# A graph network layer: eight narrow source matmuls, gathers and scatters four by four, node weights loaded later

## The chip, the cores and the metric

The kernel runs on one core of a Trainium2 chip. The metric is the device time of one execution in microseconds. All engines are named as in the profile: PE does matmuls, DVE, ACT and POOL work on elements, SP issues most DMAs, and POOL issues the indirect ones.

## The reference

50000 nodes with 160 features each (64 scalars, 32 vectors of 3), 50000 edges, sorted by one end. All is float32.

```
h = relu(layernorm(x))
s, v = h[dst][:, :64], h[dst][:, 64:]            # per edge, the far node's features
m0 = s@Wm_ss*dist + (v.r)@Wm_vv + s@Lm_s         # messages, scaled by constants
m1 = (s@Wm_sv)*r + (v@Wm_vs)*dist + v@Lm_v
agg = segment_sum(concat(m0, m1), src)           # per node: a0 (64), a1 (32 x 3)
u0 = einsum(nu,nv,uvw->nw; xs, a0, Wu_ss) + einsum(nui,nvi,uvw->nw; xv, a1, Wu_vv) + xs@Lu_s
u1 = einsum(nu,nvi,uvw->nwi; xs, a1, Wu_sv) + einsum(nui,nv,uvw->nwi; xv, a0, Wu_vs) + xv@Lu_v
out = x + h + concat(u0, u1)
```

## The kernel before

There are two stages, one program after the other, each over 100 tiles of 500 (125 partitions of 4).

**Edge stage** (`edges`). Tile n is in several places at once. POOL gathers the rows of `x` for the edges of tile n+2 into `xg` with four indirect DMAs (L337), one for each of the four edges that a partition holds, and scatters the summed messages of tile n-3 with four indirect DMAs that add into `agg` in HBM (L352). DVE and ACT normalize (`scales`, `relu`), PE turns the tile and multiplies it by the weights (`products`, L624 to L627), DVE scales and adds the messages (`messages`), and PE sums the messages of equal nodes within the tile with a matrix of equal keys (`sums`, L638). ACT copies that sum from PSUM into one of two `total` buffers (L560), once the scatter of two tiles before has landed. DVE makes the indices `to_i` (L448), so that each node of a tile is named once. Two tiles can hold the same node, so a tile's first scatter waits until all scatters of the tile before have landed. POOL's order is written out by hand: for each half, two gathers and then two scatters:

```
for half in range(2):
    if not (isinstance(n, int) and n + 2 >= ET):
        gather(n + 2, (v + 2) % NX, half)
    if not (isinstance(n, int) and n < 3):
        scatter(n - 3, 1 - u, half)
```

Before the first scatter `agg` is cleared by 25 large DMAs from POOL (L124). SP loads the indices, the nodes' own rows `xn` (for the transposed copies `h_scalars` and `h_vectors` that the node stage reads) and, in its round 1, the weights of the node stage (L118, eight loads); DVE waits for these in its round 1 and scales them (`scale_node_weights`, L136 to L139).

**Node stage** (`nodes`). The two einsums of a tile are cut into 20 chunks, in four groups of five: two "vv", one "ss", two "svs". A chunk is a product on DVE (L1036) of something that lies in the four banks of the PSUM tensor `ring` with node features in SBUF; PE multiplies the product by weights and adds it up in `U0`, `U1`. For "vv" and "ss" ACT copies the sums into the ring (L976). For "svs" PE makes the content of two banks itself: `sources` (L1074) multiplies `s_a` (rows 0 to 63) and `s_b` (rows 64 to 127) by a 128-column block of `w_u`, one matmul for each, into one bank each. `FREED` says after which product the banks are free. POOL makes more products `G` (L911) and adds parts of the "vv" products (L919 to L926). PE's order is by hand: sources of chunk n+3 or n+2 at fixed places, then the accumulation of chunk n (L1098 for "svs", with other quarters "riding" along, L1146; L1114 for the rest), then what the tables `G_AFTER`, `V_AFTER`, `W_AFTER` put after chunk n. After chunk `BACK` (0) the last tile's result is turned back (L1160, L1161), DVE adds it to `X` after chunk `FINISH` (4, L1042), after chunk `TURN` PE turns the next tile's sums (L1062, L1064), and at `TAKE_SUMS` ACT copies them to `st`, from where they go through HBM into the layouts of the next tile.

Of the kernel before, what the change touches and what calls it, by code (L numbers as in the profile page):

```python
# [15 lines left out]
SUB = 4  # L16
T = R * SUB
# [141 lines left out]
def edges(nc, ctx, N, ET, x, x_t, src_col, src_row, dst_col, attr_t, consts, agg, hs, hv, ident, edge_w, prepared):  # L159
# [85 lines left out]
    def is0(n):  # L245
        return isinstance(n, int) and n == 0
# [21 lines left out]
    def _(sp):  # L268
# [32 lines left out]
        def body(n, v):  # L301
            u = v % 2
            if not (isinstance(n, int) and n + 3 >= ET):
                load_dst(n + 3, (v + 3) % NX)
            if not (isinstance(n, int) and n + 1 >= ET):
                load_nodes(n + 1, 1 - u)
            if runs(n):
                load(n, u)
            if isinstance(n, int) and n == 1:
                load_node_weights(sp)  # L310
            if runs(n - 2):
                store_turned(n - 2, u)
# [11 lines left out]
    @block.gpsimd  # L324
    def _(pool):
        def started():

            pool.sem_inc(passed, 1)

        def gather(n, v, half):  # L330
            if half == 0:
                pool.wait_ge(dst_in[v], (n - v) * (16 // NX) + 16)
                if not (isinstance(n, int) and n < NX):
                    pool.wait_ge(h_ready, n - (NX - 1))
                started()
            for a in (2 * half, 2 * half + 1):
                pool.indirect_dma_start(xg[v][:, a, :], None, x,  # L337
                                        bass.IndirectOffsetOnAxis(ap=dst_i[v][:, a:a + 1], axis=0))\
                    .then_inc(gathered[v], 16)

        def scatter(n, u, half):

            if half == 0:
                pool.wait_ge(total_ready, n + 1)
                pool.wait_ge(index_ready, n + 1)
                if is0(n):
                    table_clear(pool)
                else:
                    pool.wait_ge(added, n * 16 * SUB)
            started()  # L350
            for a in (2 * half, 2 * half + 1):
                pool.indirect_dma_start(agg, bass.IndirectOffsetOnAxis(ap=to_i[u][:, a:a + 1], axis=0),  # L352
                                        total[u][:, a, 0:D], None, compute_op=ALU.add)\
                    .then_inc(added, 16)

        for n in range(2):
            for half in range(2):
                gather(n, n, half)

        def body(n, v):  # L360
            u = v % 2
            if isinstance(n, int) and n < 2:
                clear_some(pool, n * pieces // 2, (n + 1) * pieces // 2)
            for half in range(2):
                if not (isinstance(n, int) and n + 2 >= ET):
                    gather(n + 2, (v + 2) % NX, half)
                if not (isinstance(n, int) and n < 3):
                    scatter(n - 3, 1 - u, half)

        for n in range(2 * NX):  # L370
            body(n, n % NX)
        with pool.Fori(2, ET // NX - 1) as i:
            for v in range(NX):
                body(i * NX + v, v)
        for n in range(ET - NX, ET + 3):
            body(n, n % NX)
        pool.wait_ge(added, ET * 16 * SUB)

    @block.vector
    def _(dve):  # L380
# [106 lines left out]
        def body(n, v):  # L487
            u = v % 2
            if runs(n - 2):
                messages(n - 2, u, 0)  # L490
            if runs(n):
                scales(n, v)
            if runs(n - 2):
                count(n - 2, u)
                messages(n - 2, u, 1)
            if runs(n - 3):
                index(n - 3, 1 - u)
            if runs(n):
                scales_end(n, u)
            if runs(n - 1):  # L500
                keys(n - 1, 1 - u)
            if isinstance(n, int) and n == 1:
                scale_node_weights(dve)

        rounds(dve, body)
# [154 lines left out]
def nodes(nc, ctx, NT, x_t, agg_t, out_t, hs_rows, hv_rows, bs, bv, ident, w_ss, w_vv, w_u, sum_w, lin,  # L660
# [92 lines left out]

    order_g = ["g", "g", "v", "g", "g", "g", "v", "g", "g", "g", "v", "g", "g", "g", "v", "g"]

    G_AFTER = [1, 2, 4, 5, 7, 9, 10, 12, 13, 14, 16, 18]
    V_AFTER = [3, 8, 13, 19]
    TWO_PARTS = [2, 3]
    W_AFTER = {2: 11, 3: 18}
# [23 lines left out]

        return max(m for m, (k, j0) in enumerate(chunks_g) if k == n)

    TURN = 6
    DOUBLE = {13: [0], 14: [1, 2], 18: [3], 19: [4]}
    TAKE_SUMS = 9
    BACK, FINISH = 0, 4

    def tiles(eng, body):
# [9 lines left out]
    def is0(t):  # L801
        return isinstance(t, int) and t == 0
# [252 lines left out]
    def _(pe):  # L1055
# [11 lines left out]
        def sources(t, u, n):  # L1067

            k = chunks[n][1]
            if not (is0(t) and n < 3):  # L1070
                pe.wait_ge(made, t * NCH + n - FREED[n % GROUP] + 1)
            first = BANKS[n % GROUP][0]
            for side, frm in enumerate((s_a[u][0:S, 0, :], s_b[u][S:2 * S, :])):
                ins = nc.tensor.matmul(ring[:, first + side, 0:T], w_u[S * side:S * side + S, 128 * k:128 * k + 128],  # L1074
                                       frm, start=True, stop=True).then_inc(source_ready, 1)

        plan = [("lin", 0, 0)]
        at_chunk = {}
# [85 lines left out]
        def body(t, u, last):  # L1164
            pe.wait_ge(h_ready, (t + 1) * COPIES)
            pe.wait_ge(s_in[u], (t - u) * 16 + 32)
            sources(t, u, 3)
            if not is0(t):
                pe.wait_ge(u0_out, t)
# [115 lines left out]
```

## Time and profile before

| | us |
|---|---|
| median of 3 runs | 6274.24 |
| lowest, highest | 6262.13, 6291.66 |
| the profiled execution's own time | 6301.39 |
| its span, first to last instruction | 6299.3 |
| DVE busy in the span | 5628.6 (89%) |
| PE busy | 5759.1 (91%), mean granted clock 0.966 |
| POOL busy | 5483.4 (87%) |
| ACT busy | 2602.4 (41%) |

Busy time is an average over two stages with different limits, so it has to be read by stage. The granted clock is a share of PE's full speed. POOL's busy time counts the issuing of indirect DMAs, not their landing.

### The profile page before, as it was taken

Reading aid. Unit: us, or ns where it says so; the run is one execution under the profiler, and the core shown is the slowest. Engines: PE = TensorE matmul, PEld = TensorE weight load, DVE = VectorE, ACT = ScalarE, POOL = GpSimd, SP = SyncE. Lnnn points to the kernel's source line nnn. Section 1 sums busy time; section 2 is a strip of 40 time slices with the busy share of each in tenths; the row PEclk is TensorE's granted clock in tenths of the full one; section 3 lists DMA queues with packets and bytes.
Section 4 is the critical chain, followed back from the end, with each engine's and each line's share of the span. In section 5 each row is a group of like instructions: output and inputs, shape, how many; then the busy total and the mean of one; then the engine's idle time right before and its main releaser. Section 6 shows DMA issues by size and latency. Waiting matters only on the chain.

```text
span 6299.3 us, 124983 instructions
## 1 busy us (share of the span) xinstructions
PE 5759.1 (91%) x41800; PEld 2777.4 (44%) x41800; DVE 5628.6 (89%) x8428; ACT 2602.4 (41%) x4301; POOL 5483.4 (87%) x2629
## 2 busy tenths in 40 slices
PE   4888888888859999999999999999999999999999
PEld 4888887878842323333332333323233333323232
DVE  4777776767649999999999999999999999999999
ACT  3555554555523333343434333333333333333333
POOL 4777777777759999999999999999999999999998
PEclk7999998898979999999999999999999999999999
DMA  7555544444457777777777777777777777777775
GB/s 274 98 93 94 96 91 90 90 88 90 91 96 171 167 172 167 175 165 173 168 167 173 166 175 165 174 167 168 173 166 175 166 174 166 169 172 165 175 166 119
DMA packets 521256, 943.14 MB, mean 150 GB/s; under 512 B 232204, under 2 KB 395388, under 8 KB 504972
## 3 DMA queue, kind: packets, MB, share of 16 engines
q1 hardware_dynamic: 319100, 843.97, 57.4%
q0 software_dynamic: 202000, 97.69, 9.1%
q14 instruction: 132, 1.08, 0.1%
q8 instruction: 24, 0.39, 0.0%
HBM read 745.55 MB, written 194.52 MB: 149 GB/s over the span
## 4 chain that ended last, share of the span: by engine, by line
DVE 25%; PE 24%; issue 20%; ACT 1%; DVEq 1%; DMA 0%; SPq 0%; ACTq 0%
DVE P L1036 18%; PE U L1098 8%; PE U L1114 7%; DVE VP L1036 6%; PE ring L1074 3%; PE prep L1160 2%; PE U L1103 2%; PE prep L1161 1%; ACT u L1003 1%; DVEq L1027 0%; DMA v_more<-sum_vectors 0%; DVEq L1012 0%; DVEq L1014 0%; PE U L1146 0%; DMA A<-agg 0%
## 5 line engine op out<-in xcount | busy, mean ns | idle before, releaser
L911 POOL TENSOR_TENSOR G<-s_a,s_more 128x1000 f32<-128x1000 f32 x1200 | 2778.6, 2347 | 34.0 <-DMA s_more<-sum_scalars 34.0
L1036 DVE TENSOR_TENSOR P<-ring,v_ba 128x3000 f32<-128x3000 f32 x800 | 2586.0, 3274 | 36.9 <-PE ring L1074 36.9
L1098 PE MATMUL U<-P,sum_w 128*32 128x500 f32 x9600 | 1472.3, 585 | 129.9 <-DVE P L1036 121.0
L1146 PE MATMUL U<-VP,w_vv 128*32 128x500 f32 x3200 | 1462.5, 584 | 0.0
L1036 DVE TENSOR_TENSOR VP<-ring,v_ba 128x2000 f32<-128x2000 f32 (+1 forms) x800 | 1335.5, 1711 | 61.1 <-ACT ring L976 61.1
L1114 PE MATMUL U<-G,w_ss 128*32 128x500 f32 x9600 | 1243.3, 586 | 0.0
L352 POOL DMA_INDIRECT agg<-total,to_i x400 | 813.7, 2034 | 319.1 <-DMA agg<-total,to_i 184.9
L976 ACT ACTIVATE ring<-v_more 128x1000 f32<-128x1000 f32 x600 | 480.1, 800 | 1252.3 <-DVE P L1036 1240.3
L1074 PE MATMUL ring<-s_a,w_u 64*128 64x500 f32 x1600 | 882.8, 632 | 21.8 <-DVE VP L1036 21.8
L1074 PE MATMUL ring<-s_b,w_u 64*128 64x500 f32 x1600 | 882.8, 632 | 0.0
L1098 PEld LDWEIGHTS U<-P,sum_w 128*32 128x32 f32 x9600 | 356.3, 109 | 1141.7 <-issue 647.0
L638 PE MATMUL acc<-msg,same 125*125 125x164 f32 x3200 | 784.5, 400 | 0.9 <-ACT total L560 0.9
L638 PEld LDWEIGHTS acc<-msg,same 125*125 125x125 f32 x3200 | 753.0, 324 | 1.1 <-issue 1.1
L337 POOL DMA_INDIRECT xg<-x,dst_i x400 | 509.2, 1273 | 180.6 <-issue 123.9
L922 POOL TENSOR_TENSOR VP<-VP 128x1000 f32<-128x1000 f32 x200 | 465.2, 2326 | 150.6 <-DVE VP L1036 150.6
L1114 PEld LDWEIGHTS U<-G,w_ss 128*32 128x32 f32 x9600 | 286.0, 109 | 676.6 <-issue 667.7
L624 PE MATMUL lin<-edge_w,turned 128*125 128x256 f32 x800 | 303.4, 465 | 282.2 <-DVE msg L460 282.0
L919 POOL TENSOR_TENSOR VP<-VP 128x1000 f32<-128x1000 f32 x200 | 466.6, 2333 | 100.6 <-DVE VP L1036 100.6
L1074 PEld LDWEIGHTS ring<-s_a,w_u 64*128 64x128 f32 x1600 | 235.6, 185 | 616.4 <-DVE VP L1036 325.7
L926 POOL TENSOR_TENSOR VP<-VP 128x1000 f32<-128x1000 f32 x200 | 464.4, 2322 | 15.7
L1036 DVE TENSOR_TENSOR P<-ring,s_a 128x1000 f32<-128x1000 f32 x400 | 476.0, 1190 | 0.0
L976 ACT ACTIVATE ring<-v_ba 128x1000 f32<-128x1000 f32 x200 | 160.0, 800 | 672.0 <-DVE P L1036 667.9
(79 smaller groups left out, 7516.3 us busy)
## 6 DMA issues: line engine op xcount, KB each, us to landing
v_more<-sum_vectors SPq DMA_DIRECT2D x400, 562.5 KB, 9.1
s_a<-h_scalars SPq DMA_DIRECT2D x100, 1000.0 KB, 9.8
v_ba<-h_vectors SPq DMA_DIRECT2D x200, 375.0 KB, 5.2
v_ba<-sum_vectors SPq DMA_DIRECT2D x400, 187.5 KB, 5.1
s_more<-sum_scalars SPq DMA_DIRECT2D x600, 125.0 KB, 5.8
sum_vectors<-st SPq DMA_DIRECT2D x600, 62.5 KB, 1.7
agg<-zeros POOLq DMA_DIRECT2D x25, 1262.5 KB, 41.0
xn<-x SPq DMA_DIRECT2D x100, 312.5 KB
```

The source lines that it names most:

```text
L337: pool.indirect_dma_start(xg[v][:, a, :], None, x, bass.IndirectOffsetOnAxis(ap=dst_i[v][:, a:a + 1], axis=0))\
L352: pool.indirect_dma_start(agg, bass.IndirectOffsetOnAxis(ap=to_i[u][:, a:a + 1], axis=0), total[u][:, a, 0:D], None, compute_op=ALU.add)\
L638: ins = nc.tensor.matmul(acc[0:R, a, 0:D + SUB], same[u][:, b, a:T:SUB], msg[u][:, b, :], start=(b == 0), stop=(b == SUB - 1))
L911: nc.gpsimd.tensor_tensor(G[g % NB][:, :, :], s_a[u][:, j0:j0 + JG, :], s_more[:, k - 1, :].unsqueeze(1).broadcast_to((128, JG, T)), ALU.m ...
L919: nc.gpsimd.tensor_tensor(vp[:, 0, :, :], vp[:, 0, :, :], vp[:, 1, :, :], ALU.add)\
L922: nc.gpsimd.tensor_tensor(vp[:, 0, :, :], vp[:, 0, :, :], vp[:, 1, :, :], ALU.add)\
L976: nc.scalar.activation(banks(n), frm, ACT.Copy).then_inc(copied, 1)
L1036: nc.vector.tensor_tensor(out, banks(n).unsqueeze(2).broadcast_to((128, end - first, repeats, T)), b, ALU.mult).then_inc(made, 1)
L1074: ins = nc.tensor.matmul(ring[:, first + side, 0:T], w_u[S * side:S * side + S, 128 * k:128 * k + 128], frm, start=True, stop=True).then_i ...
L1098: return nc.tensor.matmul(to, w, moving, start=False, stop=(at == stops[g] and end))
L1114: ins = nc.tensor.matmul(to, w[:, V * half:V * half + V], p[:, m, :], start=(at == first_u0 and m == 1), stop=(at == stops[m % 2] and m >= ...
L1146: ins = nc.tensor.matmul(to, w[:, V * half:V * half + V], moving, start=(n == first_ride and not half), stop=(n == last_ride))
```

## The change

1. `gather` and `scatter` lose their halves: POOL issues the four gathers of tile n+2, then the four scatters of tile n-3.
2. SP loads the node weights in round 5 instead of 1, and DVE scales them in round 7 instead of 1.
3. `sources` makes eight matmuls of 64 rows and 32 columns (a quarter of the columns for each side, the sides in turn) instead of two of 128 columns. Each of the last two counts in `source_ready`, as each of the two did. Its wait for the banks is followed by an increment of a semaphore, and so is the wait at the tile's start.
4. In PE's and ACT's order: the third and fourth G product come after chunks 5 and 6 instead of 4 and 5, the turn of the sums after chunk 7 instead of 6, and ACT's copy of them at 10 instead of 9.

```
             if runs(n):
                 load(n, u)
-            if isinstance(n, int) and n == 1:
+            if isinstance(n, int) and n == NX + 1:
                 load_node_weights(sp)
...
-        def gather(n, v, half):
-            if half == 0:
-                pool.wait_ge(dst_in[v], (n - v) * (16 // NX) + 16)
-                if not (isinstance(n, int) and n < NX):
-                    pool.wait_ge(h_ready, n - (NX - 1))
-                started()
-            for a in (2 * half, 2 * half + 1):
+        def gather(n, v):
+            pool.wait_ge(dst_in[v], (n - v) * (16 // NX) + 16)
+            if not (isinstance(n, int) and n < NX):
+                pool.wait_ge(h_ready, n - (NX - 1))
+            started()
+            for a in range(SUB):
                 pool.indirect_dma_start(xg[v][:, a, :], None, x,
...
-        def scatter(n, u, half):
-
-            if half == 0:
-                pool.wait_ge(total_ready, n + 1)
-                pool.wait_ge(index_ready, n + 1)
-                if is0(n):
-                    table_clear(pool)
-                else:
-                    pool.wait_ge(added, n * 16 * SUB)
+        def scatter(n, u):
+
+            pool.wait_ge(total_ready, n + 1)
+            pool.wait_ge(index_ready, n + 1)
+            if is0(n):
+                table_clear(pool)
+            else:
+                pool.wait_ge(added, n * 16 * SUB)
             started()
-            for a in (2 * half, 2 * half + 1):
+            for a in range(SUB):
                 pool.indirect_dma_start(agg, bass.IndirectOffsetOnAxis(ap=to_i[u][:, a:a + 1], axis=0),
...
-            for half in range(2):
-                if not (isinstance(n, int) and n + 2 >= ET):
-                    gather(n + 2, (v + 2) % NX, half)
-                if not (isinstance(n, int) and n < 3):
-                    scatter(n - 3, 1 - u, half)
+            if not (isinstance(n, int) and n + 2 >= ET):
+                gather(n + 2, (v + 2) % NX)
+            if not (isinstance(n, int) and n < 3):
+                scatter(n - 3, 1 - u)
...
-            if isinstance(n, int) and n == 1:
+            if isinstance(n, int) and n == 2 * NX - 1:
                 scale_node_weights(dve)
...
-    G_AFTER = [1, 2, 4, 5, 7, 9, 10, 12, 13, 14, 16, 18]
+    G_AFTER = [1, 2, 5, 6, 7, 9, 10, 12, 13, 14, 16, 18]
...
-    TURN = 6
+    TURN = 7
     DOUBLE = {13: [0], 14: [1, 2], 18: [3], 19: [4]}
-    TAKE_SUMS = 9
+    TAKE_SUMS = 10
...
                 pe.wait_ge(made, t * NCH + n - FREED[n % GROUP] + 1)
+                pe.sem_inc(passed_pe, 1)
             first = BANKS[n % GROUP][0]
-            for side, frm in enumerate((s_a[u][0:S, 0, :], s_b[u][S:2 * S, :])):
-                ins = nc.tensor.matmul(ring[:, first + side, 0:T], w_u[S * side:S * side + S, 128 * k:128 * k + 128],
-                                       frm, start=True, stop=True).then_inc(source_ready, 1)
+            for q in range(0, 128, V):
+                for side, frm in enumerate((s_a[u][0:S, 0, :], s_b[u][S:2 * S, :])):
+                    ins = nc.tensor.matmul(ring[q:q + V, first + side, 0:T],
+                                           w_u[S * side:S * side + S, 128 * k + q:128 * k + q + V],
+                                           frm, start=True, stop=True)
+                    if q == 128 - V:
+                        ins.then_inc(source_ready, 1)
...
             pe.wait_ge(s_in[u], (t - u) * 16 + 32)
+            pe.sem_inc(passed_pe, 1)
```

What this moves is easiest seen in the engines' orders. POOL's, from the clearing of the table (`agg<-zeros`) on, before; `xg<-x,dst_i` are gathers, `agg<-total,to_i` scatters:

```order
L124 DMA agg<-zeros 128x2525 x13
L337 DMA xg<-x,dst_i 125x160 x10
L352 DMA agg<-total,to_i 50500x160 x2
L337 DMA xg<-x,dst_i 125x160 x2
L352 DMA agg<-total,to_i 50500x160 x2
```

And now:

```order
L124 DMA agg<-zeros 128x2525 x13
L336 DMA xg<-x,dst_i 125x160 x12
L350 DMA agg<-total,to_i 50500x160 x4
L336 DMA xg<-x,dst_i 125x160 x4
L350 DMA agg<-total,to_i 50500x160 x4
```

Between the last scatter of one tile and the first of the next stood two gathers, and four stand there now; tile 5's gathers are all ahead of tile 0's scatters.

PE's, from the end of chunk 4 on in the first tile of the node stage, before; `ring` are sources, `G` POOL's products, `prep<-ident,A` is the turn of the sums:

```order
L1146 MATMUL U<-VP,w_vv 32x500
L1114 MATMUL U<-G,w_ss 32x500 [waits made_g]
L1114 MATMUL U<-G,w_ss 32x500 x3
L1074 MATMUL ring<-s_a,w_u 128x500 [waits made]
L1074 MATMUL ring<-s_b,w_u 128x500
L1114 MATMUL U<-G,w_ss 32x500 [waits made_g]
L1114 MATMUL U<-G,w_ss 32x500 x3
L1062 MATMUL prep<-ident,A 128x125 [waits a_in]
L1062 MATMUL prep<-ident,A 128x125 x3
L1064 MATMUL prep<-ident,A 32x125 x4
L1074 MATMUL ring<-s_a,w_u 128x500 [waits made]
L1074 MATMUL ring<-s_b,w_u 128x500
```

And now:

```order
L1147 MATMUL U<-VP,w_vv 32x500
L1072 MATMUL ring<-s_a,w_u 32x500 [waits made]
L1072 MATMUL ring<-s_b,w_u 32x500
L1072 MATMUL ring<-s_a,w_u 32x500
L1072 MATMUL ring<-s_b,w_u 32x500
L1072 MATMUL ring<-s_a,w_u 32x500
L1072 MATMUL ring<-s_b,w_u 32x500
L1072 MATMUL ring<-s_a,w_u 32x500
L1072 MATMUL ring<-s_b,w_u 32x500
L1115 MATMUL U<-G,w_ss 32x500 [waits made_g]
L1115 MATMUL U<-G,w_ss 32x500 x3
L1115 MATMUL U<-G,w_ss 32x500 [waits made_g]
```

The sources of chunk 8 stood behind a G product and stand now right behind chunk 4; those of chunk 9 follow two G products, and the turn comes after them.

## Rows read from the trace of the kernel before

**Rows 1.** Windows: per engine busy us (x), then PEclk, DMA share, GB/s

```profile
core 0: us, PE busy (x) PEld busy (x) DVE busy (x) ACT busy (x) POOL busy (x), PEclk, DMA share, GB/s
16.00:101.00 85.00, 11.64 (x48) 9.99 (x48) 13.07 (x61) 13.81 (x33) 27.76 (x37) 0.59 1.01 407
121.00:1763.00 1642.00, 1422.14 (x7654) 1360.87 (x7653) 1187.92 (x6008) 863.92 (x2109) 1251.74 (x757) 0.91 0.49 92
1926.00:6253.00 4327.00, 4177.98 (x33128) 1322.23 (x33124) 4290.63 (x2059) 1664.95 (x2058) 4064.01 (x1764) 1.00 0.74 169
```

**Rows 2.** Timeline of POOL, edge stage: start us, us, engine, line, xcount [idle before]

```profile
1000.68 2.00 POOL L352 DMA_INDIRECT agg<-total,to_i  x1 [0.30 <-issue]
...
1004.55 1.25 POOL L337 DMA_INDIRECT xg<-x,dst_i  x1 [0.30 <-issue]
1009.56 2.02 POOL L352 DMA_INDIRECT agg<-total,to_i  x1 [3.77 <-DMA agg<-total,to_i]
...
1025.96 2.02 POOL L352 DMA_INDIRECT agg<-total,to_i  x1 [1.00 <-DMA agg<-total,to_i]
```

**Rows 3.** Groups of POOL, 121 to 1763 us: busy us, mean ns, idle before

```profile
L352 POOL DMA_INDIRECT agg<-total,to_i x379 | 771.7, 2036 | 289.6 <-DMA agg<-total,to_i 172.3 <-issue 92.9 <-DVE to_i L448 15.3
L337 POOL DMA_INDIRECT xg<-x,dst_i x378 | 481.8, 1275 | 115.2 <-issue 114.9 <-ACT hg L523 0.3
```

**Rows 4.** Timeline of POOL: first scatter of tile 0 and of tile 94

```profile
121.80 2.08 POOL L352 DMA_INDIRECT agg<-total,to_i  x1 [15.34 <-DVE to_i L448]
...
1754.91 2.02 POOL L352 DMA_INDIRECT agg<-total,to_i  x1 [4.26 <-ACT total L560]
```

**Rows 5.** Timeline of POOL after the last gather: scatters four in a row

```profile
1791.62 1.98 POOL L352 DMA_INDIRECT agg<-total,to_i  x1 [0.30 <-issue]
1797.78 1.98 POOL L352 DMA_INDIRECT agg<-total,to_i  x1 [4.18 <-DMA agg<-total,to_i]
```

**Rows 6.** Timeline of POOL: waits over 3.45 us, first and last of 21

```profile
867.73 2.02 POOL L352 DMA_INDIRECT agg<-total,to_i  x1 [4.31 <-DMA agg<-total,to_i]
...
1718.67 2.02 POOL L352 DMA_INDIRECT agg<-total,to_i  x1 [3.66 <-DMA agg<-total,to_i]
```

**Rows 7.** Timeline of DVE, start of the edge stage

```profile
93.74 0.45 DVE L136 SCALAR_TENSOR_TENSOR lin<-lin,lin_eye 64x64 f32<-64x64 f32 x2 [67.64 <-DMA back_v<-const_back_v]
...
111.88 1.00 DVE L393 BATCH_NORM_STATS2 stats<-xn 125x6 f32<-125x160 f32 x4
```

**Rows 8.** DMA issues, 35 to 40 us: xcount, median us to landing

```profile
xg<-x,dst_i POOLq DMA_INDIRECT x3, 66.3
```

**Rows 9.** Waits of DVE, node stage: us in total, times, longest us

```profile
DVE P L1036 <- PE ring L1074: 36.9, 99, 0.5
```

**Rows 10.** Timeline of DVE, node stage

```profile
4007.16 6.47 DVE L1036 TENSOR_TENSOR P<-ring,v_ba 128x3000 f32<-128x3000 f32 x2 [0.37 <-PE ring L1074]
```

**Rows 11.** Timeline of PE, same stretch

```profile
4005.03 1.02 PE L1114 MATMUL U<-G,w_ss 128*32 128x500 f32 x8
4005.98 0.68 PE L1074 MATMUL ring<-s_a,w_u 64*128 64x500 f32 x1
...
4006.50 0.58 PE L1074 MATMUL ring<-s_a,w_u 64*128 64x500 f32 x1
...
4007.02 1.04 PE L1114 MATMUL U<-G,w_ss 128*32 128x500 f32 x8
```

**Rows 12.** Timeline of PE: matmuls of 64 rows and 32 columns

```profile
4039.17 0.61 PE L1103 MATMUL U<-s_a,lin 64*32 64x500 f32 x2 [0.24 <-ACT u L1003]
4039.18 0.62 PE L1106 MATMUL U<-v_ba,lin 64*32 64x500 f32 x3
4039.59 0.61 PE L1103 MATMUL U<-s_a,lin 64*32 64x500 f32 x2
```

**Rows 13.** Timeline of PE: short matmuls, two passes each

```profile
4041.56 0.33 PE L1161 MATMUL prep<-back_s,u 128*125 128x64 f32 x2
4041.72 0.49 PE L1160 MATMUL prep<-back_v,u 128*125 128x160 f32 x2
```

More of the change, by code:

```diff
@@ L356, in _ @@
         for n in range(2):
-            for half in range(2):
-                gather(n, n, half)
+            gather(n, n)
         def body(n, v):
@@ L363, in body @@
                 clear_some(pool, n * pieces // 2, (n + 1) * pieces // 2)
-            for half in range(2):
-                if not (isinstance(n, int) and n + 2 >= ET):
-                    gather(n + 2, (v + 2) % NX, half)
-                if not (isinstance(n, int) and n < 3):
-                    scatter(n - 3, 1 - u, half)
+            if not (isinstance(n, int) and n + 2 >= ET):
+                gather(n + 2, (v + 2) % NX)
+            if not (isinstance(n, int) and n < 3):
+                scatter(n - 3, 1 - u)
         for n in range(2 * NX):
```

## The prediction

> **What bounds the kernel now.** I read the windows first, because they show that the kernel is two programs in a row. Between 121 and 1763 us, the steady part of the edge stage, POOL is busy for 1251.74 us of 1642, PE for 1422.14 at a granted clock of 0.91, DVE for 1187.92: nobody is full. Between 1926 and 6253 us, the node stage, DVE is busy for 4290.63 us of 4327 and PE for 4177.98 at a clock of 1.00 [rows 1]. So the node stage is DVE's, and the edge stage has to be read from its waits.
>
> The timeline of POOL gives the edge stage away. A scatter waits until every scatter of the tile before has landed. The last scatter of a tile is issued by 1002.68 us, two gathers follow and end at 5.80, and the next tile's first scatter starts at 9.56 after 3.77 us of idleness, released by the landing [rows 2]. The first scatters of tile 0 and of tile 94 stand 1633.1 us apart [rows 4], which is 17.37 us a tile. Four scatters of 2.036 and four gathers of 1.275 us, with 0.30 of issue before each, are 9.34 + 6.30 = 15.64 us. The groups put 172.3 us of idleness on the landing, 1.83 a tile [rows 3]; 15.64 - 0.30 + 1.83 = 17.17 is nearly the measured 17.37. POOL's order with its landing wait is the bound there. PE's 1422.14 us over 94.5 tiles are 15.0 a tile at that clock, some 13.7 (an estimate: times 0.91) at the full one; DVE's are 12.6.
>
> In the node stage a tile takes 4327/98 = 44.15 us. DVE idles in it only before one product a tile, that of chunk 8, whose sources come from PE: 99 waits, 36.9 us, 0.5 at most [rows 9], 0.37 in the tile shown [rows 10]. PE idles (4327 - 4178)/98 = 1.52 us a tile, and works for 42.63.
>
> **The edge stage, POOL's order.** Nothing is removed: the same eight DMAs a tile, four gathers and then four scatters. Between the last scatter of a tile and the first of the next now stand four gathers, 6.30 us of work, and 0.30 of issue, where two gave 3.15 + 0.30. A wait shown as w becomes w - 3.15, and is gone below 3.45. After the start 21 waits are longer than that [rows 6], and what they have above it adds up to 9.0 us, 0.10 a tile. Is four scatters in a row a heavier landing? After the last gather the kernel does just that, and waits 4.18 us from the end of the fourth [rows 5], less than 6.60. So a tile takes 15.64 + 0.10 = 15.74 us: 1.63 less, times 94 is **152 us**. That needs the rest of the loop to run in 15.74. PE's 13.7 and DVE's 12.6 fit. The gathers of tile n+2 are issued ahead of the scatters of n-3, so they are not later than now. The third gather and the fourth come earlier by two scatters; the first two scatters come later by two gathers, and who waits for them is ACT's copy into `total`, two tiles later. The bound from above is the present cycle with an early landing, 16.40 us from 1009.56 to 1025.96 [rows 2], which is what stays if ACT, DVE and PE together keep that pace; below 15.64 nothing can go.
>
> Here a rule of the notes speaks against the change. The wait after four scatters is 4.18 us with nothing else queued behind them [rows 5]. The Trainium skill, page "DMA: Bandwidth & Descriptors", section "Anatomy of one DMA — SWDGE (gpsimd) path", fits such a DMA at 2.0 us plus its bytes at 436 GB/s, for our 80 KB an estimate of 2.2 us. By that, two gathers would cover the landing already. The trace disagrees, and it decides; but what such a short landing would do is my third case below.
>
> **The start.** The node weights (2.1 MB, worked out from the shapes) leave the flood of the table's clearing, which holds the DMA engines full at 407 GB/s from 16 to 101 us [rows 1]. DVE waits 67.64 us for them until 93.74 and starts the statistics of tile 3 at 111.88 [rows 7]; the first scatter follows at 121.80 [rows 4], 9.9 us later. After the change DVE isn't stopped by the weights, but by tile 3's gathers, which stand in POOL's queue behind the clearing: 66.3 us from an issue at 35 to 40 [rows 8], so about 104, and 5 less without the 2.1 MB at 407 GB/s: 99. Plus 9.9 gives 109 for the first scatter, 13 earlier. The weights are now loaded with tile 5's indices, in a stage where DMA has half its time free, and scaled by DVE with tile 7. I give 2 us back for them: **11 us**. The bounds are 0 (tile 3's data comes no earlier) and 23 (the first scatter right behind the clearing).
>
> **The node stage.** Sources first. Now a call is two pairs of matmuls: from 5.98 to 7.02, and 0.11 more after the 0.84 that the eight before it take: 1.15 us [rows 11]. The linear part has five matmuls of 64 rows and 32 columns, on both halves of the rows and on the same columns: all start within 0.01 us, and the second pass 0.42 later [rows 12]. Eight of them I price as two such passes, 0.84, plus the two changes of tile shape of about 0.11 each: 1.06. PE gains 0.09 a call, 0.7 us in a tile's eight. The bounds: 0.84 from above, and a call of 1.93 if the halves of the rows took turns. DVE, which is the bound, gets none of this but for the wait before chunk 8. One G product's 0.84 us is moved from before these sources to behind, and they take 0.09 less, so they are ready 0.9 us earlier, where DVE waits 0.37 to 0.5 [rows 9, 10]. The wait goes: **37 us**. Next late is nobody: ahead of the following sources, chunk 9's, stand two G products instead of one and the turn, and those two fill no more than the time until DVE frees the banks. `TAKE_SUMS` 10 has ACT copy the sums some 2 us later, with loads for the next tile that have more time than that. Nine increments behind waits are added a tile on PE. Two such stand ahead of the linear part already, in an idle time of 0.24 us with the wait itself [rows 12], so one costs 0.12 at most, and nine fit into the 1.52 of idleness; without that cover they'd be 1.1 us a tile. I cost these at nothing.
>
> **The sum.** 152 + 11 + 37 = 200 us. The profiled execution took 6301.39 us (span 6299.3), 27 above the median of the runs shown, 6274.24. 6301 - 200 = 6101. If the 27 us lie in landing waits, which the change covers anyway, that is the time; if they lie everywhere, it is 6074. Long waits come in the second half of the stage, so I hold with the first, and take **6095 us**.
>
> **The rivals.** Half a percent, 31 us, is about what a measurement of this kernel can tell from no change.
> 1. Forecast, 6095 us: chance 0.80.
> 2. Another loop than POOL's keeps the edge stage at 16.40 us a tile: 0.97 x 94 = 91 instead of 152, so 6101 + 61 = 6162. For it: DVE waits for ACT's `total` and PE for DVE's messages in the stage now. Against: those are waits behind the landing. 0.09.
> 3. The edge stage stays at 17.37, because what releases the scatter isn't covered by gathers (the copy into `total`, which released the one of tile 94 [rows 4]): 6101 + 152 = 6253, no change that counts. Against: 172.3 us against some single cases [rows 3]. 0.03.
> 4. PE's issue bounds the sources. The short matmuls of `back` take 0.16 us for two matmuls and two weight loads [rows 13], 0.04 us each. A call issues 32 of these: 1.28, plus 0.22, 1.50: 0.35 x 8 = 2.8 us more on PE, 45.43 a tile, 1.28 over 44.15, and 98 tiles lose 125 us, besides the 37 that don't come: 6263, no change. Against: the 0.04 holds work of the array too, and five loads and five matmuls go in 0.04 us altogether [rows 12]. 0.03.
> 5. Slower: the halves of the rows take turns, the pass is 0.84 us and a call 1.93, 0.78 more. PE then needs 42.63 + 6.24 = 48.87 us a tile, becomes the bound, and 4.72 x 98 = 463 us are lost against 163 won: 6601. The kernel gets slower once a call takes more than about 1.55 us: (163/98 + 1.52)/8 = 0.40 over 1.15. Against: the five matmuls [rows 12]. 0.04. The Trainium skill, "TensorEngine Tiling (Array Packing)", section "Restrictions and Gotchas", says that different row tiles cannot use one PSUM bank at the same time; here each half has a bank of its own, as in the linear part, so by that rule too they overlap.
>
> **How the numbers follow.** The first two cases hold 0.89. The range reaches from 6055 (the 27 us everywhere, and a start that gains 23) to 6165 (the second case); it leaves out the other three and the edges, some 0.18. Faster by over half a percent is below 6243: cases 1 and 2 and a bit of the rest, 0.90. Within: 0.05. Slower: 0.05.
>
> **What would show it.** The POOL timeline: cycles of 15.7 us from scatter to scatter, landing waits summing up to some 10 us instead of 172. The clock of the edge stage nearer 1.00. The first scatter at about 109 us. DVE's waits for the ring near 0, tiles of 43.8 us. Source calls near 1.06 us with eight matmuls starting together. Wrong would be: landings that take longer than 6.6 us behind four gathers, DVE or ACT idle waiting on each other at 16.4, or source calls over 1.3.

## The result

The change makes the kernel slower: 6706.23 us median (6701.39 to 6709.5, four executions) against 6282.95 for the kernel before (6262.13 to 6295.33), a ratio of 1.0677, with an interval of 1.0644 to 1.071. I had forecast 6095 and a range up to 6165, and none of my five cases holds this time. The profiled execution took 6709.5 us, its span is 6707.7.

The stage that was to gain most did gain. The timeline of POOL in the edge stage of the changed kernel (start us, us, engine, line, xcount, idle before) shows the first scatters of two tiles in a row:

```profile
1004.55 2.04 POOL L350 DMA_INDIRECT agg<-total,to_i  x1 [0.30 <-issue]
...
1020.10 2.18 POOL L350 DMA_INDIRECT agg<-total,to_i  x1 [0.30 <-issue]
```

They are 15.55 us apart with only issue time before each, where [rows 2] had a wait of 3.77. The waits of POOL between 130 and 1640 us (total us, times, longest) have the landing once, where [rows 3] had 172.3 us of it:

```profile
POOL agg L350 <- ACT total L556: 17.4, 4, 4.7
...
POOL agg L350 <- DMA agg<-total,to_i: 2.0, 1, 2.0
```

DVE's first product of the node stage starts at 1685.98 us, in the kernel before at 1869.26: 183 us won. So the node stage, from there to the span's end, grew from 4430.0 to 5021.7 us. The windows of the changed kernel (columns as in [rows 1]) show that DVE isn't full there any more, and PE neither:

```profile
2000.00:3000.00 1000.00, 881.05 (x8612) 267.83 (x8604) 872.43 (x418) 338.26 (x420) 824.16 (x358) 0.93 0.69 151
```

If nobody is full, somebody waits for something that isn't work. The waits of 2200 to 6500 us name it:

```profile
PEld ring L1072 <- issue: 731.7, 769, 5.8
...
DVE P L1032 <- PE ring L1072: 285.4, 89, 7.3
DVE P L1032 <- remote: 260.3, 38, 8.5
PE U L1104 <- issue: 216.6, 42, 6.8
```

DVE waits 546 us for the sources, 89 times and 38 times ("remote" is a release whose source the profile doesn't show; these are the same products). PE in turn waits for "issue": it has no operand to wait for and still starts nothing. The timeline of PE has two such stalls in every two tiles:

```profile
3993.20 0.58 PE L1072 MATMUL ring<-s_a,w_u 64*32 64x500 f32 x1 [3.89 <-issue]
...
4000.05 0.99 PE L1104 MATMUL U<-s_a,lin 64*32 64x500 f32 x1 [4.80 <-issue]
...
4000.83 1.04 PE L1104 MATMUL U<-s_a,lin 64*32 64x500 f32 x1
...
4092.40 1.01 PE L1072 MATMUL ring<-s_a,w_u 64*32 64x500 f32 x1 [4.25 <-issue]
4099.25 0.99 PE L1104 MATMUL U<-s_a,lin 64*32 64x500 f32 x1 [3.34 <-issue]
```

From 4000.05 to 4099.25 is 99.2 us for two tiles, 88.3 before. PE's loop (`Fori` in `tiles`) has two tiles as its body. So the two stalls come once a loop round, on both sides of the round's first sources. After the second one the second pass of the linear part (L1104) starts 0.78 us behind the first, in [rows 12] 0.42: the granted clock is 0.50 from 4000 to 4002 us, which is the level of 1.2 GHz, 0.63 from 4002 to 4006, and 1.00, which is 2.4 GHz, from 4006 on. The DMA queues show what PE waits for. Part 3 of the page (packets, MB, share of 16 engines) has this line for the kernel before:

```profile
q8 instruction: 24, 0.39, 0.0%
```

and for the changed one the line below. With it come the page's granted clock by slices, and the two groups that stand idle for the sources, DVE's products (busy us, mean ns, then the idle time and what ended most of it) and PE's sources:

```profile
PEclk7999999998999999999999999999999899999999
...
q8 instruction: 451, 7.39, 0.5%
...
L1032 DVE TENSOR_TENSOR P<-ring,v_ba 128x3000 f32<-128x3000 f32 x800 | 2591.0, 3276 | 619.7 <-PE ring L1072 311.6
...
L1072 PE MATMUL ring<-s_a,w_u 64*32 64x500 f32 x6400 | 1003.7, 638 | 225.0 <-issue 202.7
```

There are 427 more packets of instructions, of 16 KB each (7.39 MB over 451). The loop runs 48 rounds and jumps back 47 times, and 427/47 is 9.1: nine blocks of code for each jump, and four more that the longer program can account for. The Trainium skill, page "Runtime: NRT & Kernel Launch", section "Instruction fetch mechanics", says that PE's instruction memory holds 2048 instructions, is refilled in blocks of 16 KB with 256 instructions each, and that a taken branch whose target is outside the current window of two such blocks forces a DMA fetch before execution goes on. The trace agrees in the block's size, and in a stall behind the jump. It doesn't agree in the two blocks: the kernel before jumps back over some six blocks of code, 47 times, with 24 packets in the whole span.

By the program, PE's loop has 346 matmuls in the kernel before and 442 in the changed one. With two weight loads and two passes for each [rows 13], and 75 other instructions in the loop's listing, that is 1459 and 1843. (Waits and increments that are instructions of their own are left out, 9 of them before and 26 in the change and in every run that has its increments; the 128 that e5 and e6 add are counted below.) The theory: the loop's code no longer fits, and all of it is fetched again in each round.

### The profile page after: what moved, and what is told of

It reads as the page before. It is cut to its first block, busy times and chain, and to the rows that moved or that the text cites. A ratio compares the mean times of both kernels' runs of the same rounds, so it can differ in the third digit from the quotient of the medians.

```text
span 6707.7 us, 144931 instructions
## 1 busy us (share of the span) xinstructions
PE 5867.5 (87%) x51400; PEld 2730.2 (41%) x51400; DVE 5636.5 (84%) x8428; ACT 2584.4 (39%) x4301; POOL 5474.2 (82%) x2629
## 3 DMA queue, kind: packets, MB, share of 16 engines
q8 instruction: 451, 7.39, 0.5%
## 4 chain that ended last, share of the span: by engine, by line
PE 28%; issue 22%; DVE 22%; ACT 1%; DVEq 1%; DMA 0%; SPq 0%; ACTq 0%
DVE P L1032 16%; PE U L1115 8%; PE U L1099 8%; DVE VP L1032 6%; PE ring L1072 5%; PE U L1104 3%; PE prep L1161 2%; PE prep L1162 1%; ACT u L999 0%; ACT ring L972 0%; PE prep L1058 0%; PE prep L1060 0%; DMA v_more<-sum_vectors 0%; DVEq L1023 0%; DVEq L1008 0%
## 5 line engine op out<-in xcount | busy, mean ns | idle before, releaser
L1032 DVE TENSOR_TENSOR P<-ring,v_ba 128x3000 f32<-128x3000 f32 x800 | 2591.0, 3276 | 619.7 <-PE ring L1072 311.6
L1099 PE MATMUL U<-P,sum_w 128*32 128x500 f32 x9600 | 1455.9, 585 | 114.5 <-DVE P L1032 114.5
L1147 PE MATMUL U<-VP,w_vv 128*32 128x500 f32 x3200 | 1447.5, 585 | 0.0
L1032 DVE TENSOR_TENSOR VP<-ring,v_ba 128x2000 f32<-128x2000 f32 (+1 forms) x800 | 1335.6, 1711 | 57.4 <-ACT ring L972 57.4
L1115 PE MATMUL U<-G,w_ss 128*32 128x500 f32 x9600 | 1224.6, 586 | 0.0
L1072 PE MATMUL ring<-s_a,w_u 64*32 64x500 f32 x6400 | 1003.7, 638 | 225.0 <-issue 202.7
L1072 PE MATMUL ring<-s_b,w_u 64*32 64x500 f32 x6400 | 1004.5, 638 | 0.0
L1072 PEld LDWEIGHTS ring<-s_a,w_u 64*32 64x32 f32 x6400 | 171.9, 108 | 867.9 <-issue 867.6
L1032 DVE TENSOR_TENSOR P<-ring,s_a 128x1000 f32<-128x1000 f32 x400 | 476.1, 1190 | 0.0
L1104 PE MATMUL U<-s_a,lin 64*32 64x500 f32 x400 | 226.5, 788 | 264.6 <-issue 249.8
```

The lines of the kernel that those rows point to most:

```text
L1032: nc.vector.tensor_tensor(out, banks(n).unsqueeze(2).broadcast_to((128, end - first, repeats, T)), b, ALU.mult).then_inc(made, 1)
L1072: ins = nc.tensor.matmul(ring[q:q + V, first + side, 0:T], w_u[S * side:S * side + S, 128 * k + q:128 * k + q + V], frm, start=True, stop= ...
L1099: return nc.tensor.matmul(to, w, moving, start=False, stop=(at == stops[g] and end))
L1115: ins = nc.tensor.matmul(to, w[:, V * half:V * half + V], p[:, m, :], start=(at == first_u0 and m == 1), stop=(at == stops[m % 2] and m >= ...
L1147: ins = nc.tensor.matmul(to, w[:, V * half:V * half + V], moving, start=(n == first_ride and not half), stop=(n == last_ride))
```

## The experiments

Ratios are to the kernel before, timed beside each. "Code packets" are q8's, in the whole span of the profiled execution.

| run | median us | ratio (95% interval) | code packets |
|---|---|---|---|
| the change | 6706.23 | 1.0677 (1.0644 to 1.071) | 451 |
| e1_two_wide | 6074.84 | 0.9653 (0.9623 to 0.9684) | 24 |
| e2_before_eight | 6718.89 | 1.0684 (1.0624 to 1.0743) | 451 |
| e3_half_eight | 6075.13 | 0.9652 (0.9621 to 0.9683) | 26 |
| e4_six_eight | 6503.33 | 1.0329 (1.0296 to 1.0362) | 450 |
| e5_half_eight_fill | 6831.93 | 1.0873 (1.0799 to 1.0946) | 451 |
| e6_wide_fill | 6247.01 | 0.9947 (0.9925 to 0.9969) | 34 |
| e7_gathers_only | 6123.6 | 0.9745 (0.9694 to 0.9796) | 24 |
| e8_order_only | 6229.23 | 0.9931 (0.9902 to 0.9959) | 24 |
| e9_eight_short_loop | 6073.43 | 0.9703 (0.9677 to 0.9729) | 25 |
| e10_five_eight | 6072.34 | 0.9703 (0.9677 to 0.9729) | 27 |
| e11_two_of_64 | 6130.81 | 0.9792 (0.9745 to 0.9838) | 70 |
| e12_late_weights | 6247.38 | 0.9992 (0.9976 to 1.0008) | 24 |
| e13_two_of_64_shift_64 | 6073.16 | 0.9681 (0.9642 to 0.972) | 26 |
| e14_two_of_64_shift_128 | 6084.12 | 0.9699 (0.966 to 0.9739) | 26 |
| e15_five_eight_shift_128 | 6743.8 | 1.0754 (1.0706 to 1.0801) | 450 |
| e16_six_eight_shift_128 | 6734.6 | 1.0736 (1.0692 to 1.0781) | 451 |
| e17_six_eight_shift_160 | 6087.7 | 0.9717 (0.9676 to 0.9758) | 28 |
| e18_change_shift_64 | 6375.01 | 1.0169 (1.0126 to 1.0213) | 452 |

**Is it the narrow sources, whatever else changed?** e1 is the change with the two wide matmuls; e2 is the kernel before with the eight narrow ones and the increments.

```
-            for q in range(0, 128, V):
-                for side, frm in enumerate(...):          # eight of 32 columns
+            for side, frm in enumerate(...):              # two of 128 columns
```

> The change with its sources as two matmuls of 128 columns again; gathers and scatters four by four, late weights, increments and the order tables stay. Theory A (PE's loop over two tiles has outgrown the room for its code: 442 matmuls in the body instead of 346, and 356 packets of 16 KB on queue q8 between 2000 and 6000 us where the kernel before has 3): the stalls at the top of every loop round go, q8 falls back to about 24 packets, node tiles take 43.8 to 44.2 us, and the kernel 6060 to 6120 us. Theory B (the added increments behind waits, or the moved G products and turn, make PE late at the tile's start): nothing goes, 6650 to 6720.

> The kernel before with only the eight narrow matmuls and the increments. Theory A: two node tiles take about 99 us instead of 88.3, q8 carries about 9 packets of 16 KB a round, 6283 + 49 x 10.9 = about 6820 us, since the edge stage stays slow. Theory B': the narrow matmuls are harmless by themselves and only the order tables or the edge stage hurt: 6250 to 6290.

They part cleanly: 6074.84 and 6718.89. In e1 DVE is busy for all of each 1000 us, as its windows say:

```profile
2000.00:3000.00 1000.00, 974.50 (x7738) 311.21 (x7740) 1000.00 (x482) 389.91 (x481) 950.64 (x413) 1.00 0.79 171
```

So the sources cost all that was lost, and the rest of the change is worth 227 us in the profile (span 6072.4 against 6299.3). The price isn't the same in both: e2 loses 420 us to the kernel before beside it (6718.89 less 6298.75), where 534 were expected (49 times 10.9), and the change loses 632 to e1, each with 451 packets.

**Is it each call, or the length of the loop?** e3 and e4 make some of the eight calls of a tile narrow, those for chunks below 10 (four calls) and below 15 (six).

```
-            for q in range(0, 128, V):
+            w = V if n < 10 else 128        # e4: n < 15, e10: n < 14
+            for q in range(0, 128, w):
```

> The change with narrow sources for chunks below 10 only (four of eight calls a tile), two wide ones for the others: 394 matmuls in the body, some 1650 instructions of PE by the records (four for a matmul), against 1843 with all and 1459 before. Theory A: there is a step. If the room ends above 1650, no fetches and about 6090 us; if below, all of the loss, about 6700. Theory D (each narrow matmul costs by itself): half of the loss, about 6400.

> Narrow sources for six of eight calls: 418 matmuls in the body, some 1750 instructions. Theory A: either about 6090 or about 6700, with or without fetches on q8, nothing between. Theory D: about 6550.

If each narrow call cost something, half of them would cost half of 632 us. They cost nothing, 6075.13, while six calls cost 428. A step, not a slope. In e4 PE's timeline has the first stall at the same place of the round, and the second, shorter, at a G product behind it:

```profile
3999.85 1.01 PE L1073 MATMUL ring<-s_a,w_u 64*32 64x500 f32 x1 [4.90 <-issue]
4009.54 0.58 PE L1116 MATMUL U<-G,w_ss 128*32 128x500 f32 x1 [2.22 <-issue]
```

**Does other code do the same?** e5 is e3 with eight increments of a semaphore ahead of each call, 128 instructions more in a round and no matmul; e6 puts them into e1.

```
+            for _ in range(8):
+                pe.sem_inc(passed_pe, 1)
```

> The half-narrow version (6075 us, no fetches) with eight increments of a semaphore that nobody waits for ahead of each sources call: 128 instructions more in PE's loop body, no matmul more. Theory A (room for code): the fetches on q8 come back, about 9 packets a round of the loop, and with them PE idle times of 4 to 6 us near the loop's top: 6480 to 6750 us. Theory D (the number of narrow matmuls matters, not of instructions): no fetches; the increments cost what they cost in the next run.

> The same eight increments ahead of each call, with the sources as two wide matmuls: 1459 + 128 instructions, below the 1650 that did fit. Theory A: no fetches; only the increments' own price, between 6075 (hidden) and 6200 us. If an increment by itself made PE fetch, q8 would be busy here too.

e5 fetches in each round and e6 in one of 47 (34 packets), and they are 585 us apart, with the same narrow calls in e5 that cost nothing in e3. So it is the code's length, not what the code does. e5's time, 6831.93, is above the 6750 expected: the increments have a price of their own. e6 shows it: its tile is 45.40 us instead of 43.69, 1.71 us for 64 of them, 0.027 each. That is only what is left after PE's other work has covered the rest; e14 below shows the whole of it.

**Can all eight narrow calls stay?** e9 keeps them and shortens the loop elsewhere (376 matmuls): of the pair products' sums it issues one matmul in four, so a part of `U0` isn't computed.

```
                     for half in range(2):
+                        if kind == "ss_g" and m + half > 0 and at not in (first_u0, stops[0], stops[1]):
+                            continue
```

> The changed kernel with its eight calls of sources() as eight narrow matmuls each, as in the change, but with less other code in TensorE's loop: of the four matmuls of each pair product's sum (kind ss_g) one is issued and three are left out, save for the first and last group, so that part of the sums U isn't computed. By the program, matmuls of the loop fall from 442 to 376 (the wide-source kernel has 346, the half-narrow one without fetches 394, the six-of-eight one with fetches 418). Theory A, the loop's code is what costs: below the half-narrow kernel's size nothing is fetched again, q8 instruction shows about 2 packets in 2000:6000, the tile is 43.7 us, the median 6075 (6065 to 6085), span 6075. Rival B, eight narrow calls cost by themselves (row groups, columns, or issue): the instruction packets or the waits of about 1.3 to 5 us at L1032 stay for each round, and the time stays over 6500. Rival C, PE's busy share is what costs: leaving out 66 matmuls of about 0.21 us per two tiles gives back at most 14 us of the 10.9 + 0 that each two tiles lost; B and C differ in q8, which C keeps at about 350 packets.

6073.43: nothing is fetched again, and DVE waits for nothing between 2000 and 6000 us. Rivals B (narrow calls cost by themselves) and C (PE's busy share costs) fall.

**The parts by themselves.** e7 is the kernel before with the gathers and scatters four by four, e8 with the three tables of the order alone, e12 with the late weights alone.

> The kernel before with only the gathers and scatters four by four. Edge stage at 15.5 us a tile instead of 17.4, as in the changed kernel's trace: 6283 - 94 x 1.85 = about 6110 us; q8 quiet. If the late weights were needed for that, or the order tables carried the gain: 6200 or more.

> The kernel before with only the order tables (two G products and the turn of the sums later, the sums' copy at 10). My term: DVE's wait of 0.37 us before chunk 8 goes, 37 us: about 6250. Rival: another wait takes its place, 6283 and more.

> The kernel before with the late node weights alone (load_node_weights at n == NX + 1 and scale_node_weights at n == 2 * NX - 1). Forecast on record for this part of the change: 11 us less, with the first scatter near 109 instead of 121.80. From the runs so far (first scatter 116.56 against 123.01 where all but this was equal, start of the node stage 1688.68 against 1692.65): 4 us less, 6279 (6274 to 6283), ratio 0.9994; a gain of 11 us would be 6272, ratio 0.9983. Rival: with scatters two by two the start is not what sets the edge stage's end, and the two kernels are equal, 6283.

In e7 (6123.6, expected 6110) all of the gain is in the edge stage: the first node product at 1692.65 instead of 1869.26, 176.6 us, and a node stage of 4430.0 us as before. In e8 DVE's wait for the ring is gone and the tile takes 43.69 us instead of 44.15; 0.46 by 98 tiles is 45. Its times spread by 60 us (6221.36 to 6281.68). e12 has its first scatter at 116.44 instead of 121.80, and its interval reaches from 15 us less to 5 more: between 4 and 11 us it doesn't decide. The better row for that is e7 against e1, which has the late weights and the order besides: first scatter 123.01 and 116.56, start of the node stage 1692.65 and 1688.68, 4 us.

**Where does it begin?** e10 has five narrow calls (406 matmuls), e11 all eight, as four matmuls of 64 columns (378).

```
-            for q in range(0, 128, V):
+            w = 2 * V
+            for q in range(0, 128, w):
```

> Narrow sources for chunks n < 14, five of the eight calls; 406 matmuls in the loop, between the 394 that fetch nothing and the 418 that fetch about 9 blocks of 16 KB a round. Theory A (one size decides: either the whole loop stays in TensorE's memory or most of it is fetched each round): one of two times, 6075 without instruction packets or 6450 to 6520 with about 350 of them in 2000:6000, nothing between. Rival D (the cost grows with the number of instructions over a limit): a time between, about 6200 to 6350 and 100 to 250 packets.

> The changed kernel with sources as four matmuls of 64 columns (two rows by two column halves) instead of eight of 32; 378 matmuls in the loop. Theory A: no fetches, DVE stays the bound with 43.69 us per tile, 6075 (6070 to 6082), the same as two matmuls of 128 columns: a shorter source call buys nothing where DVE never waits for the ring. Rival: DVE's rate in the wide kernel hides waits of some 10 ns per chunk on PE, then 5 to 20 us less than 6075.

My theory said that both are 6075 or e10 lies above. The longer loop, e10, is the clean one, and e11 spreads from 6095.51 to 6171.02. Its page has this line:

```profile
q8 instruction: 70, 1.15, 0.1%
```

That is 45 packets above the 25 of a kernel that doesn't fetch again: nine blocks at 5 of 47 jumps, in this execution of 6143.4 us; its spread suggests that the others fetched in fewer or more rounds, which no trace shows. DVE's waits, 2000 to 6000 us, fit:

```profile
DVE P L1032 <- PE ring L1073: 53.8, 12, 7.1
```

So length alone doesn't order the kernels. What was left was the place of the loop in the program. In e13 to e18 the loop is unchanged and only moved, by increments issued once ahead of it:

```
+        for _ in range(64):                 # 128 in e14, e15, e16; 160 in e17
+            pe.sem_inc(passed_pe, 1)
         turn_sums(0)
         tiles(pe, body)
```

> The kernel with sources as four matmuls of 64 columns, with 64 increments of a semaphore issued once on TensorE ahead of turn_sums(0); the loop's code is unchanged, 64 instructions further on. By 0.027 us each the increments are worth 1.7 us, once. Theory S (length alone decides, and the 4 rounds with a fetch of e11 are chance): again some 40 to 80 packets of q8 in the span and 6095 to 6171. Theory P (the loop's place decides as well): either no round fetches, 6075 (6070 to 6082) and about 25 packets, or many more do, up to 6500 and over.

> The same with 128 increments, 3.5 us at most. Theory S: 40 to 80 packets and 6095 to 6175 again. Theory P: differs from e11 or from the shift by 64 by over 30 us, to 6075 or to 6200 and over.

> The kernel with five of eight calls narrow (406 matmuls in the loop, 6072.34 and no fetches), its loop 128 instructions further on. Theory S: 6076 (6070 to 6082), no round fetches. Theory P: it may begin to fetch, in some rounds (6090 to 6300) or in all (6450 to 6520, 350 packets in 2000:6000).

> The kernel with six of eight calls narrow (418 matmuls in the loop, 6503.33 with a fetch in every round), its loop 128 instructions further on. Theory S: 6500 (6480 to 6520), 350 packets in 2000:6000. Theory P: it may stop, 6076.

The place decides as well. 64 instructions ahead cure e11 (6073.16), and 128 turn the clean e10 from 6072.34 into 6743.8. Each of the two differs from its unmoved twin by instructions that run once. e15 and e16 do fetch in every round, but at 6743.8 and 6734.6 they are far above the 6450 to 6520 expected for that.

e14's 11 us over e13 are at its start: the first node product is at 1697.02 instead of 1687.45. Its expectation allowed 3.5 us for 128 increments at 0.027 each. But ahead of the loop PE has nothing else to do. DVE's wait for the first product is 54.38 us in e13, 64.32 in e14 with 64 more of them, and 69.42 in e17 with 32 more again: 0.16 each. So 0.027 was the price behind other work, and not an increment's own.

**One rule for all.** The two tiles ahead of the loop are the same code as its body, so a longer body also begins later. I put each loop's begin on a scale of 256 instructions, counted from e10's, and add its length; the sum is where it ends. Begins of 208 are taken as 48 before the next block, a choice fitted to the rows up to e16, and tested by e17. e2 has the change's code on PE and its place. The last column is of the profiled execution.

```
run            length  begin  end   rounds that fetch
e1             1459      16   1475  none
e13            1587     -48   1539  none
e3             1651     -48   1603  none
e14            1587      16   1603  none
e10            1699       0   1699  none
e9             1579     136   1715  none
e6             1587     144   1731  one (34 packets)
e11            1587     144   1731  five
e4             1747      48   1795  all
e15            1699     128   1827  all
e5             1779      80   1859  all
e16            1747     176   1923  all
the change     1843     144   1987  all
```

The ends are in order: none to 1715, some at 1731, all from 1795. e10's real begin within its block is not known. At least 48 makes the begins of 208 cross into the next block, and at most 77 keeps e9 below 7 x 256 = 1792. Within these the rows put the limit between 1763 and 1872, and 1792 is the only whole number of blocks in there (the waits and increments left out of the listing shift the ends by up to 26). In words: the loop stays if it touches at most seven blocks. e6 and e11 lie at the limit itself. The Trainium skill, page "Runtime: NRT & Kernel Launch", section "Instruction fetch mechanics", gives TensorE's memory 2048 instructions, by an estimate eight such blocks; that the eighth is where the next block arrives is argued, not shown. Why a round fetches nine blocks, where e4's loop touches eight, stays open.

The rule says that e17 fetches nothing and e18 in every round. By length alone both would fetch, and by the place alone neither.

> The kernel with six of eight calls narrow (418 matmuls in the loop; 6503.33 as it stands, 6734.6 with 128 increments ahead), now with 160 increments ahead. Rule R, seven blocks: by the kernels so far the loop of this kernel begins some 96 to 125 instructions into a block as it stands and 224 to 253 with 128 more; with 160 it begins 0 to 29 into the next, and its 1747 instructions by matmul records end within seven blocks of 256 (1792). So no round fetches: about 27 packets in the span, 6080 (6073 to 6090). Rival, length alone decides above some 1700 and the place only below: 6500 to 6750 and 450 packets.

> The change itself (442 matmuls in the loop, 1843 by matmul records, more than seven blocks at any place) with 64 increments ahead, the place where it begins nearest to a block's start. Rule R: it goes on fetching in every round, 450 packets, 6500 to 6760. Rival, the place alone can mend any of these loops: 6080 and 27 packets.

Both fell as the rule says in what is fetched. e17, 32 instructions on from a place where each round fetches, has this line:

```profile
q8 instruction: 28, 0.46, 0.0%
```

and e18 this one:

```profile
q8 instruction: 452, 7.41, 0.6%
```

e17's loop (begin -48) ends at 1699, e18's at 1795. e18's time I missed: 6375.01, below the 6500 expected as the least. It fetches as much, but PE's timeline shows one stall a round over 1 us, not two:

```profile
4031.49 1.01 PE L1072 MATMUL ring<-s_a,w_u 64*32 64x500 f32 x1 [5.32 <-issue]
...
4125.44 0.81 PE L1072 MATMUL ring<-s_a,w_u 64*32 64x500 f32 x1 [4.73 <-issue]
```

From one to the next are 93.95 us for its two tiles, 99.2 in the change's. So the fetches have no fixed price. That it depends on where in the body PE meets a block that hasn't come fits these stalls, but isn't shown by itself.

## Why the prediction was wrong, step by step

**The step that failed is the sources and the increments, in the part on the node stage.** I priced them in PE's time, "PE gains 0.09 a call", "I cost these at nothing", and concluded that DVE "gets none of this". As PE's work both held: in the trace of the change the eight matmuls of a call start together between 4012.31 and 4012.35, the second passes 0.44 later, and the next group starts at 4013.30, some 1.1 us after the place of the call's first passes was free (the passes before it begin at 4011.79 and are 0.42 apart), for 1.06 forecast. The increments did come at nothing: e1 has them and e8 doesn't, and both need 43.69 us a tile. But the bound of 0.12 us for one was too low, since it takes 0.16 where nothing covers it. What had no term is that 96 more matmuls in the loop are some 384 more instructions, and that PE's loop, longer by these, was fetched again in each of its rounds. The runs put 632 us on it (6706.23 less 6074.84), which shows as DVE's 619.7 us of idleness at L1032. That the loop was long could have been read before: the order of the engines gives its length, and the kernel before already had two tiles of code in its body. Where the limit lies could not.

**The rivals.** Cases 4 and 5, by which the issue or the row halves would make the call longer, were wrong in their mechanism, since the call takes 1.1 us. Case 5's 6601 was near the time by luck: its reason, halves that take turns, is not what happened. Case 2 (16.40 us a tile) and case 3 are excluded by e7.

**The edge stage** was right in the mechanism, and mis-sized: 152 forecast, 176.6 in e7. The tile takes 15.55 us on average (first scatter at 123.01, that of tile 94 at 1584.74), where I had 15.74, which is 18 us of the missing 25. The granted clock is up from 0.92 to 0.96 (120 to 1000 us in both kernels), in the direction forecast. With the gathers in the way not even the 21 long waits of [rows 6] were left.

**The start**: 11 forecast, about 4 shown. DVE is no longer stopped by the weights, but tile 3's gathers are there at 108.53 in the change's trace, not at 99, and so the first scatter is at 116.22, not at 109.

**The node stage's order**: 37 forecast, 45 shown by e8. The wait before chunk 8 was 0.37 in [rows 10], but the tile lost 0.46 to it.

**The sum without the failed step** would have been a little low in its gain: 200 us forecast, 227 shown by e1's span, and 6074.84 for the 6095 forecast. So the range held e1, and not the kernel that I was to forecast. The range's lower end doesn't follow from its terms either: 6301 - 200 - 27 - 12 is 6062, and not 6055.

The version to use is e1, or e3, e10 or e13, which fetch nothing either: 6072 to 6075 us, 3 to 3.5% faster than the kernel before (e9 too has that time, but leaves out a part of the sums). Narrow sources gain nothing over it, since DVE is full at 43.69 us a tile; e1 has the shortest loop and so the most room.

## What to carry to other kernels

Before a matmul in a hardware loop is split into narrower ones, or a loop is unrolled further, count the engine's instructions in the body, not only its time; near the limit the next edit can cost a tenth of the kernel, as here, whatever it does. In a profile three lines together give it away: more packets of the instruction queue than once through the program, waits of several microseconds for "issue" at the same instruction of each round, and a busiest engine that isn't full. And such a loop should be kept well below the limit, since code ahead of it, which runs once, can move it over.

## What the runs showed of the hardware

- A loop on PE that ended at 1795 or beyond on the scale above was fetched again in each round, about nine blocks of 16 KB for each of 47 jumps (450 to 452 packets in all seven such kernels); one that ended at 1715 or below was not (24 to 28). In the two kernels at 1731 some jumps fetched, again nine blocks each, and others didn't.
- The same fetches cost 632 us in the change and about 300 in e18 (6375.01 less 6074.84); what sets the price, most likely where in the body they are met, is open.
- After a stall of 4.80 us PE's passes are 0.78 us apart instead of 0.42, at a granted clock of 0.50; the clock's lower level adds to the stall.
- An increment of a semaphore on PE took 0.16 us ahead of the loop, where nothing covered it (e13, e14, e17), and made a tile longer by 0.027 in e6, behind other work.
- Four scatters of 80 KB land within the 6.3 us that four gathers take, in nearly every tile: between 130 and 1640 us the changed kernel waits once for them longer than an issue takes, 2.0 us.
